# A decoder layer on one core: head halves paired for the rotary turn, exponentials kept in the scores' banks, and another order of loads in the dense steps

**Profiler page.** The page is one execution under the profiler, slowest core; times in us unless marked ns, Lnnn a source line. Parts: engine busy times, 40 slices in busy tenths (PEclk is TensorE's granted clock), DMA queues, the critical chain, the costliest instruction groups (busy, mean ns, idle before and its releaser), DMA issues. The chain is left out here.

```text
span 1503.1 us, 20047 instructions
## 1 busy us (share of the span) xinstructions
PE 1321.1 (88%) x7016; PEld 1120.5 (75%) x7025; DVE 1036.4 (69%) x2061; ACT 703.4 (47%) x1395; POOL 614.8 (41%) x454
## 2 busy tenths in 40 slices
PE   5989998989899989999898887969999666788998
PEld 4879996777777878788777776858887554556777
DVE  7785257887777888888888864637675326577863
ACT  4412264555555656566556575623333223355440
POOL 5776765665666666767567442200000000020100
PEclk9999998999999999999999988989999778898999
DMA  6033264257356392745657578784223342300011
GB/s 238 21 117 115 78 190 147 94 155 228 113 139 226 113 292 94 193 123 148 174 148 173 177 254 264 217 227 151 95 96 113 135 157 99 99 3 3 27 42 44
DMA packets 132996, 207.44 MB, mean 138 GB/s; under 512 B 9616, under 2 KB 66960, under 8 KB 129312
## 3 DMA queue, kind: packets, MB, share of 16 engines
q1 hardware_dynamic: 128864, 176.79, 35.3%
q0 software_dynamic: 4032, 29.36, 10.0%
HBM read 147.40 MB, written 88.08 MB: 157 GB/s over the span
## 5 line engine op out<-in xcount | busy, mean ns | idle before, releaser
L1571 PE MATMUL banks<-ob_hi,oa_hi 128*128 128x512 f32 x384 | 160.1, 417 | 62.6 <-DVE ob_lo L1224 60.1
L1766 POOL TENSOR_TENSOR resid<-resid,colterm 128x1024 f32<-128x1024 f32 x8 | 19.8, 2485 | 441.4 <-ACT colterm L1823 350.6
L1187 DVE TENSOR_TENSOR pT_lo<-banks,pT_hi 128x512 fp32r<-128x512 f32 (+1 forms) x192 | 103.9, 594 | 121.5 <-ACT pT_hi L939 121.3
L946 ACT ACTIVATE prob<-prob,small 128x512 f32<-128x512 f32 (+3 forms) x256 | 141.0, 552 | 51.1 <-DVE small L1196 51.0
L1221 DVE TENSOR_TENSOR oa_lo<-oraw,oa_hi 128x1024 fp32r<-128x1024 f32 x48 | 58.8, 1224 | 150.2 <-ACT oa_hi L925 150.1
L1209 DVE TENSOR_SCALAR prob<-prob,small 128x384 f32<-128x384 f32 (+2 forms) x192 | 159.4, 884 | 2.3
L1529 PE MATMUL banks<-xc,nring_hi_b 128*128 128x512 f32 x448 | 144.9, 405 | 15.9 <-DVE n_turn L1147 13.8
L1571 PE MATMUL banks<-ob_lo,oa_hi 128*128 128x512 f32 x384 | 158.2, 412 | 0.0
L1571 PE MATMUL banks<-ob_hi,oa_lo 128*128 128x512 f32 x384 | 157.2, 409 | 0.0
L925 ACT CAST oa_hi<-oraw 128x1024 fp32r<-128x1024 f32 x48 | 50.3, 1048 | 228.3 <-PE banks L1571 100.7
L939 ACT CAST pT_hi<-banks 128x512 fp32r<-128x512 f32 (+1 forms) x192 | 86.8, 523 | 140.2 <-PE banks L1499 140.2
(11 more groups left out here) (237 smaller groups left out, 3502.0 us busy)
## 6 DMA issues: line engine op xcount, KB each, us to landing
q_raw<-qk_dram SPq DMA_DIRECT2D x64, 256.0 KB, 3.3
o_S<-o_st SPq DMA_DIRECT2D x64, 256.0 KB, 4.4
qk_dram<-q_made SPq DMA_DIRECT2D x64, 256.0 KB, 2.1
w<-in_L_attn_Wo SPq DMA_DIRECT2D x32, 512.0 KB, 6.8
oraw<-o_S SPq DMA_DIRECT2D x32, 512.0 KB, 3.7
nraw<-in_L_attn_Wq SPq DMA_DIRECT2D x56, 256.0 KB, 5.2
o_S<-o_S POOLq DMA_DIRECT2D x12, 1024.0 KB, 13.0
o_S<-o_N POOLq DMA_DIRECT2D x12, 1024.0 KB, 13.9
```

The costliest lines, as they stand in the source:

```text
L946: nc.scalar.activation(prob[:, sl], prob[:, sl], ACT.Exp, bias=shift[:, i:i + 1], scale=-1.0, accum_out=total[:, i:i + 1]).then_inc(exp_do ...
L1187: nc.vector.tensor_tensor(pT[1][:, sl], turned_chunk(turned, mixed, c), as32(pT[0][:, sl]), ALU.subtract).then_inc(pT_lo, 1)
L1571: ins = nc.tensor.matmul(step_bank(m, t), oa[a][:, s % 2, k, t * P:(t + 1) * P], ob[c][:, s % 2, k, :], start=(q == 0 and k == 0 and i == ...
```

**Timings so far.**

| | before |
|---|---|
| median, us | 1509.59 |
| profiled execution, us | 1504.89 |
| its span, us | 1503.1 |
| mean granted clock | 0.954 |
| TensorE busy | 1321.1 us, 88% |
| VectorE busy | 1036.4 us, 69% |
| ScalarE busy | 703.4 us, 47% |
| GpSimd busy | 614.8 us, 41% |
| DMA | 207.44 MB, mean 138 GB/s |

**Computes.**

```python
# x (2, 512, 1024), ctx (2, 1024, 1024), all float32
h = layernorm(x)
q = (h @ Wq)  # 32 heads of 128;  k, v = h @ Wk, h @ Wv  # 8 heads of 128
q, k = rope(q), rope(k)      # t * cos + rotate_half(t) * sin, rotate_half = [-t[64:], t[:64]]
attn = softmax(causal(q @ k.T / sqrt(128)))
x = x + (attn @ v) @ Wo      # Wo (4096, 1024)
q1, q2 = fake_quant(layernorm(x)), fake_quant(ctx)
x = x + q1 @ q2
h = layernorm(x)
g = gate(softmax(top16((h @ Wr.T) @ keys.T)))  # 64 experts of rank 8
x = x + ((h @ A.T) * g) @ B.T * 2
```

**Change tried.** The seven jobs of a narrow panel no longer make one head each way: the weights' columns are taken so that one result holds the first half of head 0 and the second half of head 1, the other the two halves left. So the partner of each element in the turn lies on the same partition of the other result, and the turn takes two full-height products by sin and cos for each result on VectorE and two additions or subtractions for each batch on GpSimd. A narrow panel is loaded in 2 transfers instead of 4, and its results are stored in 8 half-height transfers instead of 4. Two units get another number of jobs. Three of a unit's four exponentials are written to the score banks and normalised from there. Of Wo, 16 pieces are loaded early, two a unit; the other 16 in dense steps 2 to 9, two a step; the sums of Wo in the first product come four steps later, and its banks are read five steps later. The rows of `x` are spread over other steps. The first two rows of `ctx` are loaded at step 28, and the others each stand two steps later in the queue.

```diff
-                     for p in ((0, 1, 2) if u in (4, 8, 12, 16) else (0,) if u == 52 else (0, 1))]
+                     for p in ((0, 1, 2) if u in (3, 5, 8, 12, 16) else (0,) if u in (50, 52) else (0, 1))]
...
-TURNS = {"P2": 0, "P5": 1, "P4": 2, "P3": 3}
-TURN_OF = {(0, 0): 0, (1, 1): 1, (1, 0): 2, (0, 1): 3}
+TURNS = {"P4": 0, "P3": 1}
...
-EARLY = 28
+EARLY = 2 * PAIRS
...
     def n_quarter(e, name):
-        return nraw[:, e % 2, QUARTER[name], :]
+        cols = slice(1, 3) if name[1] == "1" else slice(0, 4, 3)
+        return nraw[:, e % 2, int(name[2]), :, cols, :]
...
+    def made_half(b, i):
+        return (n_u[:, 1, :] if i else n_sin[:]) if b else n_turn[:, i, :]
...
+    def score_tile(i):
+        s, c = SCORE_AT[i]
+        return score[:, s, c:c + P * (i + 1)]
...
+            W, head, _ = narrow_head(e)
+            for k in range(2):
+                sp.dma_start(nraw[:, e % 2, k].rearrange("p k a c -> p k (a c)"),
+                             W[k * 512:k * 512 + 512, head * HEAD:(head + 2) * HEAD].rearrange("(k p) c -> p k c", p=P)
+                             ).then_inc(n_in[e % 2][k], 16)
...
+            e, b = j // 7, TURNS[SEQ[j % 7]]
+            head = narrow_head(e)[2]
+            sp.wait_ge(turn_made, 2 * e + b + 1)
+            for n, (x, y) in enumerate(((0, 1), (1, 0))):
+                rows = slice(64 * n, 64 * n + 64)
+                sp.dma_start(qk_dram[head + n, b, 64 * x:64 * x + 64], made_half(b, 0)[rows, :]).then_inc(q_kept[b], 16)
+                sp.dma_start(qk_dram[head + n, b, 64 * y:64 * y + 64], made_half(b, 1)[rows, :]).then_inc(q_kept[b], 16)
...
         for u in range(1, UNITS):
+            if (u - 1, 0) in JOB_AT:
+                keep_turned(JOB_AT[u - 1, 0])
             if u + 2 < UNITS:
                 load_q(u + 2)
             if u % 4 == 1 and half_of(u) + 1 < HALVES:
                 load_kv(half_of(u) + 1)
-            if (u - 1, 0) in JOB_AT:
-                keep_turned(JOB_AT[u - 1, 0])
...
-                for n in range(early, min(early + 3, EARLY)):
+                for n in range(early, min(early + 2, EARLY)):
                     load_wo_early(n)
-                early = min(early + 3, EARLY)
+                early = min(early + 2, EARLY)
         keep_out(UNITS - 2)
         load_step(0)
         load_step(1)
         keep_out(UNITS - 1)
         sp.wait_ge(mix_done, UNITS)
-        rest = list(range(early, 4 * PAIRS))
+        for n in range(early, EARLY):
+            load_wo_early(n)
         for s in range(2, STEPS):
             load_step(s)
-            for n in rest[3 * (s - 2):3 * (s - 1)]:
-                load_wo_early(n)
-            if 4 <= s < 4 + TT:
-                t = s - 4
+            if s < 2 + PAIRS:
+                load_wo_early(2 * PAIRS + s - 2)
+                load_wo_early(3 * PAIRS + s - 2)
+            for t in {10: (0, 1), 11: (2, 3), 14: (4,), 16: (5,), 18: (6,), 20: (7,)}.get(s, ()):
                 sp.dma_start(resid[:, t, :], x_t[t]).then_inc(x_in[t], 16)
-            n = s - 4 * PAIRS + 2
-            if n == 0:
+            if s == 4 * PAIRS - 4:
                 sp.wait_ge(o_kept[0], o_count(UNITS - 2))
-            if 0 <= n < 2 * KT:
+                load_ctx(0)
+                load_ctx(1)
+            n = s - 4 * PAIRS
+            if 2 <= n < 2 * KT:
                 load_ctx(n)
             n = s - 4 * PAIRS - 1
             if n == 0:
-                sp.wait_ge(wt_sum, 4 * PAIRS)
+                sp.wait_ge(wt_sum, 3 * PAIRS)
...
-            nc.gpsimd.tensor_tensor(q_made[:, n % 2, :], n_turn[:, 0, :], n_turn[:, 1, :], ALU.add
-                                    ).then_inc(turn_made, 1)
+                nc.gpsimd.tensor_tensor(x, x, q_made[:, 0, :], ALU.subtract)
+                nc.gpsimd.tensor_tensor(y, q_made[:, 1, :], y, ALU.add).then_inc(turn_made, 1)
...
+                act.wait_ge(masked_done, 4 * u + (1, 3, 3, 4)[n])
+                nc.scalar.activation(prob[:, sl] if n == 0 else score_tile(i), prob[:, sl], ACT.Exp,
+                                     bias=shift[:, i:i + 1], scale=-1.0, accum_out=total[:, i:i + 1]
+                                     ).then_inc(exp_done, 1)
...
-        def job_turn(b, n):
-            if n >= 1:
-                dve.wait_ge(turn_made, n)
-            nc.vector.tensor_tensor(n_turn[0:64, 0, :], b[64:128, :], sin[64:128, :], ALU.mult)
-            nc.vector.tensor_tensor(n_turn[64:128, 0, :], b[0:64, :], sin[0:64, :], ALU.mult)
-            nc.vector.tensor_tensor(n_turn[:, 1, :], b, cos[:], ALU.mult).then_inc(job_read, 1)
+        def job_turned(b, with_sin, with_cos):
+            nc.vector.tensor_tensor(with_sin, b, sin[:], ALU.mult)
+            nc.vector.tensor_tensor(with_cos, b, cos[:], ALU.mult).then_inc(job_read, 1)
...
             elif p == "P2":
-                job_turn(b, 4 * e + TURNS[p])
+                if e:
+                    dve.wait_ge(q_kept[0], 64 * e)
+                job_turned(b, made_half(0, 1), made_half(0, 0))
...
+                job_turned(b, made_half(1, 0), made_half(1, 1))
             elif p == "P4":
+                if e:
+                    dve.wait_ge(turn_made, 2 * e)
+                else:
+                    for n in (2, 3):
+                        dve.wait_ge(st[n], 16 * ((TILES - 8) // 4 + 4))
                 link(nc.vector.tensor_tensor(b, b, n_p1[:], ALU.add))
-                job_turn(b, 4 * e + TURNS[p])
+                job_turned(b, q_made[:, 0, :], q_made[:, 1, :])
...
             for i in TILE_ORDER[1:]:
                 sl = slice(PROB_AT[i], PROB_AT[i] + P * (i + 1))
-                ins = nc.vector.tensor_scalar(prob[:, sl], prob[:, sl], inv[:, i:i + 1], None, ALU.mult)
+                ins = nc.vector.tensor_scalar(prob[:, sl], score_tile(i), inv[:, i:i + 1], None, ALU.mult)
...
+            if 4 <= s < 4 + PAIRS:
+                wt(0, s - 4)
+            if 1 <= m < 4:
                 wt(m, q)
-            else:
+            elif m >= 4:
                 quant_ctx(s - 4 * PAIRS)
-            if m >= 1 and q == 1:
+            if m >= 1 and q == (6 if m == 1 else 1):
                 read_banks(m - 1)
-            if m >= 1 and q == 2:
+            if m >= 1 and q == (7 if m == 1 else 2):
...
```

More of the change, by code:

```diff
@@ L150, in build @@
             small = sb2("small", [P, 256], F32)
-            sb2("unused", [P, H], F32)
+            n_sin = sb2("n_sin", [P, H], F32)
             o_st = [sb2("o_st0", [P, H], F32)]
@@ L156, in build @@
             vv = [sb2(f"v_{n}", [P, 2, TPB, HEAD], F32R) for n in ("hi", "lo")]
-            nraw = sb2("nraw", [P, 2, 4, H], F32)
+            nraw = sb2("nraw", [P, 2, 2, KT // 2, 4, 64], F32)
             n_u = sb2("n_u", [P, 2, H], F32)
@@ L169, in build @@
             heads = (kv_raw, q_raw, [q_first, q_second], q_made, prob, pT, small, mask, o_st, kT, vv)
-            narrow = (nraw, ((hi_a, hi_b), (lo_a, lo_b)), n_u, n_turn, n_ta, n_p1)
+            narrow = (nraw, ((hi_a, hi_b), (lo_a, lo_b)), n_u, n_turn, n_sin, n_ta, n_p1)
         with ExitStack() as third:
@@ L259, in attention @@
     kv_raw, q_raw, qh, q_made, prob, pT, small, mask, o_st, kT, vv = heads
-    nraw, nrings, n_u, n_turn, n_ta, n_p1 = narrow
+    nraw, nrings, n_u, n_turn, n_sin, n_ta, n_p1 = narrow
     w00, w11, w10, w01, oa, p1, ob, oraw = outp
@@ L292, in attention @@
     o_kept = [sem(f"o_kept{n}") for n in range(2)]
-    n_in = [[sem(f"n_in{n}{q}") for q in range(4)] for n in range(2)]
+    n_in = [[sem(f"n_in{n}{q}") for q in range(2)] for n in range(2)]
     n_sum, n_hi, n_lo = sem("n_sum"), sem("n_hi"), sem("n_lo")
@@ L303, in attention @@
     oa_hi, ob_hi, oa_lo, ob_lo = sem("oa_hi"), sem("ob_hi"), sem("oa_lo"), sem("ob_lo")
-    step_done, out_read, wt_sum = sem("step_done"), sem("out_read"), sem("wt_sum")
+    step_done, out_read, wt_first, wt_sum = sem("step_done"), sem("out_read"), sem("wt_first"), sem("wt_sum")
     Z2, R2 = scal[:, 3:4], calc[:, 1:2]
@@ L382, in narrow_head, with panel_of @@
         return (Wk, head, head) if kind == "k" else (Wq, head, GROUPS + head)
-    def turn_of(kind, head, b):
-        return 4 * NARROW_HEADS.index((kind, head - head % 2)) + TURN_OF[head % 2, b]
+    def panel_of(kind, head):
+        return NARROW_HEADS.index((kind, head - head % 2))
     def steps_of(u):
@@ L397, in n_quarter, with split @@
     def n_quarter(e, name):
-        return nraw[:, e % 2, QUARTER[name], :]
+        cols = slice(1, 3) if name[1] == "1" else slice(0, 4, 3)
+        return nraw[:, e % 2, int(name[2]), :, cols, :]
+    def split(ap):
+        return ap.rearrange("p (k a c) -> p k a c", k=KH, a=2)
     def n_factor(j):
         p = SEQ[j % 7]
-        return n_ta[:] if p == "P5" else n_quarter(j // 7, FACTOR[p])
-    def turn_needed(u):
-        return turn_of("q", 4 * (u // 8) + u % 4, batch_of(u))
+        return split(n_ta[:]) if p == "P5" else n_quarter(j // 7, FACTOR[p])
+    def made_half(b, i):
```

(83 more changed lines are left out.)

**Outcome.** The kernel now needs 6.1% less time.

The changed kernel takes 1417.1 us (median of 4 runs, 1416.81 to 1418.26) beside 1509.2 us for the kernel before in the same session: a ratio of 0.9386 (95% interval 0.9366 to 0.9406), 92 us less. The prediction said 1415 us. The total agrees; none of its four terms came out at its size.

What follows compares the result with a forecast made beforehand. TensorE was taken to set the attention stage's pace, with gaps from a late chain; the last dense steps waited in the sync queue. 35 + 12 + 50 - 5 = 92 us gave 1418 us; predicted 1415 us, range 1380 to 1448.

Steps and rivals of the forecast that it cites:

- four terms: Units 35 us, early Wo loads 12 us, end of the dense steps 50 us, less 5 us for heavier dense-step loads.
- surest term: End of the dense steps: context rows set two steps later end the sync queue's wait of 137.9 us; 50 us saved.
- denser transfers: End of the dense steps: about 98 us instead of 155, but counted as 50 us saved with transfers denser.
- eighteen steps: End of the dense steps, about 1155 to 1310 us: eighteen steps take about 98 us instead of 155.
- deduction for bandwidth: End of the dense steps: the saving was set at 50 us, allowing for denser transfers.
- over 1.2 us less a unit: Attention chain: normalising from banks takes 0.55 us for 384 columns, 0.25 us for 128, instead of 1,170 and 948 ns.
- 35 us for the stage: Attention stage: of some 0.12 ms taken from VectorE, 35 us (15 to 60) counted, as TensorE is above nine tenths busy.
- dropped turn operations: Paired halves drop one of three turn operations, 64 of 684 ns: 44 us of VectorE, mostly beside the chain.
- split but small: Attention stage: the stores are split by the change but small; no cost of their own was counted.
- one row: Profile row for the attention stage: the transposes wait 33.6 us in 600 us, read as lateness of the chain with normalising.
- Fewer early Wo loads: Between 900 and 1000 us: early Wo loads stand before the inputs; sixteen instead of 28 return about 12 us.
- the denser steps: Dense steps loading 1.5 MB each for eight steps, after fewer early Wo loads: may cost 5 us.

**Why the total was right and its terms were not.**

**What caused the gain: the wait in the sync queue.** Before, the queue that issues all loads stood, in each of the last dense steps, at the load of a context row until the row two earlier had been quantised in that same step, and the next step's input could only be issued afterwards. A step of 24 matmuls took 10.4 us (156.2 us for 15) where TensorE takes 5.4 us when nothing holds it; in that stretch it stood idle for 14.3 of 50 us and ran at a granted clock of 0.81. With each row two steps later the wait fell from 137.9 to 29.1 us, the granted clock rose to 1.00 (1150 to 1200 us), and a step takes 5.8 us. That is the main cause: this reordering undone in the changed kernel costs about 71 us of the 92 us (1488.2 us), and made alone in the kernel before it gives 71 us (1436.07 us beside 1507.44 us). The prediction named this mechanism as its surest term. Its size was short: it worked out 57 us and took 50 us for denser transfers, and the stretch measured 68.6 us less. Two steps of that working failed. It put eighteen steps into the 155 us, though at its own 10 us a step these hold fifteen or sixteen; fifteen steps at 5.4 us are 81 us, and 155 less 81 is 74 us. And the deduction for bandwidth never came: DMA ran at 225 GB/s and, in the kernel with the reordering alone, at 267 GB/s while TensorE ran on.

**The units: right about the operation, too high on what it is worth.** The prediction said that the normalising, read from a bank, would cost over 1.2 us less a unit; it measured 1.29 us less (2.73 to 1.44 us). It counted 35 us for the stage with the dropped turn operations, and the stage gave 19.6 us. The step that failed is the one that put the stores at nothing ("split but small"): the next paragraph finds most of the missing 15.4 us there. The prediction also read too much into one row. Of the 33.6 us that the transposes waited, only 12.9 us were for the normalising; 20.6 us were for ScalarE's copy of the attention output (`o_st`).

**The parts of the unit stage do not add up.** The exponentials in the banks alone, in the kernel before, gave 25 us; put back into SBUF in the changed kernel they cost only 6 us. It would be easy to say that the dropped turn operations had already taken the same wait away, but the traces say otherwise. The transposes' matmuls waited 14.8 us for the normalising in the kernel before, 1.0 us in the changed kernel, and 17.8 us in the changed kernel with the exponentials in SBUF: without the banks that wait is as long as ever. What fell instead, in that last run, was ScalarE's wait for late queries, from 28.8 to 14.1 us. It lay 6.1 us behind the changed kernel before those late queries (unit 11), 2.7 us ahead of it after the two longest waits for them (unit 30), and 6.0 us behind again in unit 57. So the late queries hid part of what the banks are worth there. How much the banks are worth in a changed kernel whose queries come in time is not shown; no run had that.

**Where the rest of it went.** The prediction took the stores to be small and free. They are small, but the change also put those of a unit's first job ahead of the next query's load, in a queue that waits in order. The load then went out later (335.87 us instead of 329.69 us in the worst unit) and into a burst of accumulations of 1 MB each; ScalarE waited 12 us for one query, and 28.8 us in all where it had waited 1.8 us. A load that meets such a burst was as slow in the kernel before (one issued at 337.76 us took 14.4 us), but ScalarE did not wait for that one. With only the order of loads and stores put back, the changed kernel took 1403.56 us, 13 us less; in its trace the unit stage took 747.3 us, 30.1 us less than in the kernel before. So the unit stage had 30 to 33 us in it, near the 35 us forecast, and 10 to 13 us of them were lost to a place in a queue that the prediction had put at nothing. Where the last few us of the 35 went is open.

**Fewer early Wo loads returned nothing.** The prediction expected 12 us from 900 to 1000 us, as if the early loads were what held the inputs back. From the start of unit 56 to the first dense matmul it is 105.7 us before (861.4 to 967.1) and 108.2 us after (841.0 to 949.2), and the longest unit there, unit 61, takes 20.3 us instead of 21.4 us. The first dense steps keep their stall: the third and fourth took 18.7 and 7.3 us before and 11.5 and 11.2 us after, and in the changed kernel TensorE is busy 40.75 of the 50 us from 950 us on, at a DMA share of 0.95. (In the window from 900 to 1000 us TensorE's idle time did fall from 24.4 to 15.8 us, but the changed kernel is 18 us further on in its work there.) So the traces show no gain from the moved loads; no run had this part by itself. The 5 us that the denser steps were to cost did not show either, as that stretch took 1.6 us less.

That the total came so close is luck: its terms missed in opposite ways, 19 us too little for the end of the dense steps, 15 us too much for the units, 12 us too much for Wo, and 7 us too much taken off for the denser steps. 92 + 18.6 - 15.4 - 12 + 6.6 = 89.8 us; less 2.1 us that came in before the units and after the dense steps, that is the 87.7 us between the two spans. The forecast of 1415 us was also 3 us below the prediction's own sum (1509.59 less 92 is 1418 us), for which it gave no reason.

**Why the normalising was slow in SBUF.** The kernel before, three tiles in one unit, with GpSimd beside it (VectorE and GpSimd in order of time: start, length):

```profile
433.94 2.45 POOL L753 DMA_DIRECT2D o_S<-o_S  x3
...
435.17 6.58 DVE L1209 TENSOR_SCALAR prob<-prob,small 128x384 f32<-128x384 f32 x3
...
435.55 2.16 POOL L746 TENSOR_TENSOR q_made<-n_turn 128x512 f32<-128x512 f32 x1
436.84 2.11 POOL L708 TENSOR_TENSOR q_lo<-q_raw,q_hi 128x512 fp32r<-128x512 f32 x1
438.09 2.09 POOL L713 TENSOR_TENSOR nring_lo_a<-nraw,nring_hi_a 128x512 fp32r<-128x512 f32 x1
439.34 2.05 POOL L713 TENSOR_TENSOR nring_lo_b<-nraw,nring_hi_b 128x512 fp32r<-128x512 f32 x1
```

and two other units, one with GpSimd busy but without a DMA issue just before, one where GpSimd had just run out of work (its next operation starts at 600.49 us after 1.61 us of idle time):

```profile
323.35 3.95 DVE L1209 TENSOR_SCALAR prob<-prob,small 128x384 f32<-128x384 f32 x3
...
599.53 0.88 DVE L1209 TENSOR_SCALAR prob<-prob,small 128x384 f32<-128x384 f32 x3
```

The same three operations took 6.58 and 3.95 us while GpSimd ran without a gap, and 0.88 us while it stood. This holds throughout: in the 24 units where GpSimd stood during them they took 0.88 us each time, and in the 20 where it ran all the while 1.9 to 6.7 us, half of them about 4 us or more. The three above 6 us came within 3 us of GpSimd's issues of accumulating transfers. The spread over all of them (least, median, most, ns), before and after:

```profile
L1209 DVE TENSOR_SCALAR prob<-prob,small x192: 272/422/6212, 196.1 to 954.5; 128x384 f32<-128x384 f32 x64, 128x128 f32<-128x128 f32 x64, 128x256 f32<-128x256 f32 x64
```

```profile
L1231 DVE TENSOR_SCALAR prob<-banks,small x192: 340/476/621, 198.9 to 936.8; 128x384 f32<-128x384 f32 x64, 128x128 f32<-128x128 f32 x64, 128x256 f32<-128x256 f32 x64
```

The Trainium skill's page GPSIMD Engine Reference, section Specifications, says that GpSimd's SBUF interfaces are shared with VectorE, with contention for VectorE instructions in a two-port mode or with two SBUF inputs; its page VectorE: DVE Perf Modes, section What auto-detection actually checks, gives the two-port mode to an operation with one source when source and destination are both in SBUF and their outer dimensions are even or equal. These traces agree: with the source in a bank the worst case fell from 6,212 to 621 ns, while the least rose from 272 to 340 ns.

**What to carry to other kernels.**

In a queue that issues loads in program order, a wait holds back everything behind it: place each load where its wait is already over, and look first for a "queue waited for" row that is as long as the slow stretch itself. Do not add the worth of two parts that were each measured alone: taking a part out of the finished kernel can show too little, since another wait grows or shrinks in its place, so read which waits changed and not only the time. And price a store by what stands behind it in the queue, above all where a burst of large transfers follows.

**What the runs showed of the hardware that had not been expected.**

- An SBUF to SBUF `tensor_scalar` of 128 to 384 columns is the faster form only while GpSimd leaves it alone: three tiles take 0.88 us then, against 1.27 us from a bank, but 4 us at the median and up to 6.7 us when GpSimd is busy. The mean over the units favours the bank, 1.44 us against 2.73 us.
- A 256 KB load issued at 335.87 us, 7.7 us after the first of three accumulating transfers of 1 MB each, landed after 14 us; the median of such loads is 3.8 us.
- With 267 GB/s moving, TensorE kept its full pace (223 matmuls in 50 us at granted clock 1.00), so traffic near that level did not slow it by itself.
